# A scan with D ahead of the z group, B transposes one step early, D in two column tiles, and the first z outputs in places of their own

## What was changed

- The padded B tile btm shrinks from [128, 1024] (each head's 64 columns beside 64 zeros) to [128, 512]. D writes head p of a pair to PSUM partitions 64p to 64p+63 with a 64-column stationary tile, each matmul complete by itself, where before two 128-column matmuls were added up.
- In the scan, Bt of a step comes one step early, G of the next step stands between the Y groups, and D comes ahead of the z group. Bt of step 0 moves into the next chunk's main stage after x group 13. In step 0 the z group is ahead of Bt of step 1.
- In the tail, c1 and c2 (softplus) come ahead of the layernorm tiles N1 of the next chunk in the list.
- The z outputs of chunk 0 go to places of their own in bf, ct and eb, which are not in use then, instead of the two halves of zst; the first b waits for those stores.

```diff
 def scan_steps(m, fill):
     out = []
+    out += [("G", m, 0, 0), ("G", m, 0, 1)]
     for su in range(NSUB):
-        out += [("Bt", m, su), ("G", m, su, 0), ("G", m, su, 1)]
-        out += fill[su][0]
+        nxt = su + 1 < NSUB
         out += [("D", m, su, 0), ("D", m, su, 1)]
-        out += [("Y", m, su, j) for j in range(4)]
+        out += fill[0][0] + [("Bt", m, 1)] if su == 0 else []
+        if su > 0:
+            out += ([("Bt", m, su + 1)] if nxt else []) + fill[su][0]
+        out += [("Y", m, su, 0), ("Y", m, su, 1)] + ([("G", m, su + 1, 0)] if nxt else [])
+        out += [("Y", m, su, 2), ("Y", m, su, 3)] + ([("G", m, su + 1, 1)] if nxt else [])
         out += fill[su][1]
         if su + 2 < NSUB:
             out.append(("xt", m, su + 2))
 # main_steps
+        if kind == "x" and ot == 13 and m > 0:
+            out.append(("Bt", m - 1, 0))
 # tail_steps
-        out += [("R1", m + 1), ("N1", m + 1, 0), ("T1", m + 1, 0), ("N1", m + 1, 1),
-                ("T1", m + 1, 1)]
+        out.append(("R1", m + 1))
-    out += [("dt", m), ("c1", m), ("b", m, 0)] + gate[0]
+    n1 = [("N1", m + 1, 0), ("T1", m + 1, 0), ("N1", m + 1, 1), ("T1", m + 1, 1)]
+    out += [("dt", m), ("c1", m)] + (n1 if nxt and m > 0 else []) + [("b", m, 0)] + gate[0]
...
-    elif nxt:
+    out.append(("c2", m))
+    if m > 0 and nxt:
         out += [("N1", m + 1, 2), ("T1", m + 1, 2), ("N1", m + 1, 3), ("T1", m + 1, 3)]
...
-    out += [("c2", m), ("b", m, 1)] + gate[1]
+    out += [("b", m, 1)] + gate[1]
...
-        btm = ST("btm", [128, 1024], BF16)
+        btm = ST("btm", [128, 512], BF16)
+        def zslot(m, ot):
+            if m > 0:
+                return zst, ((8 * m + ot // 2) % 2 * 2 + ot % 2) * CH
+            t, first = ((bf, 0), (ct, 4), (eb, 8), (eb, 8))[ot // 4]
+            return t, (ot - first) * CH
 # TensorE, D
-                            mm = e.matmul(pb[:, gg * HD:(gg + 1) * HD],
-                                          btm[:, g * 256 + p * 128:g * 256 + (p + 1) * 128],
-                                          xtm[:, x0_:x0_ + HD],
-                                          start=(p == 0), stop=(p == 1))
+                            lo = g * 128 + p * 64
+                            mm = e.matmul(pb[p * 64:(p + 1) * 64, gg * HD:(gg + 1) * HD],
+                                          btm[:, lo:lo + 64], xtm[:, x0_:x0_ + HD],
+                                          start=True, stop=True)
 # ScalarE, z
-                    if k >= 2 and ot % 2 == 0:
+                    if m > 0 and ot % 2 == 0:
                         e.wait_ge(sem[f"z_st{k % 2}"], 16 * (k // 2))
-                    lo = (k % 2 * 2 + ot % 2) * CH
-                    e.activation(out=zst[:, lo:lo + CH], in_=bigbank(s)[:], func=AF.Silu
+                    zt, lo = zslot(m, ot)
+                    e.activation(out=zt[:, lo:lo + CH], in_=bigbank(s)[:], func=AF.Silu
                                  ).then_inc(sem["sz"], 1)
 # ScalarE, b
+                    if m == 0 and i == 0:
+                        for k in range(2):
+                            e.wait_ge(sem[f"z_st{k}"], 16 * 4)
```

More of the change, by code:

```diff
@@ L171, in tail_steps @@
     if not nxt:
-        out += [("xt", m, 0), ("xt", m, 1), ("wout", 3)]
+        out += [("Bt", m, 0), ("xt", m, 0), ("xt", m, 1), ("wout", 3)]
     out += [("c", m, 2)] + gate[6] + sq[6:7]
@@ L479, in sp_prog @@
                     e.wait_ge(sem["xc"], KI * m + 4 * k + 4)
-                    if n >= 2:
-                        e.wait_ge(sem[f"xc_st{n % 2}"], 16 * (n // 2))
+                    if k < 2 and m > 0:
+                        e.wait_ge(sem[f"xc_st{k}"], 16 * 2 * m)
                     e.dma_start(
@@ L490, in sp_prog @@
                     e.wait_ge(sem["sz"], KI * m + 2 * k + 2)
+                    zt, lo = zslot(m, 2 * k)
                     e.dma_start(
@@ L493, in sp_prog @@
                                     [[KI * CH, 128], [1, 2 * CH]]),
-                        in_=zst[:, n % 2 * 2 * CH:(n % 2 + 1) * 2 * CH]
+                        in_=zt[:, lo:lo + 2 * CH]
                     ).then_inc(sem[f"z_st{n % 2}"], 16)
@@ L595, in pool_prog @@
             e.memset(cp[:], 0.0).then_inc(sem["zero"], 1)
-            e.memset(btm[:], 0.0).then_inc(sem["zero"], 1)
             e.memset(onesr[:], 1.0).then_inc(sem["zero"], 1)
@@ L1090, in act_prog @@
                     if m == 0 and i == 0:
-                        e.wait_ge(sem["zero"], 5)
+                        e.wait_ge(sem["zero"], 4)
                     e.wait_ge(sem["big"], NBIG[s] + 1)
@@ L1312, in dve_prog @@
                     e.tensor_tensor(
-                        out=bass.AP(btm, 0, [[1024, 128], [256, 4], [192, 2], [1, 64]]),
+                        out=btm[:].rearrange("p (a b c) -> p a b c", a=4, b=2),
                         in0=pt[:, 0:512].rearrange("p (a b c) -> p a b c", a=4, b=2),
```

## The computation

```python
x = x + 0.5 * layernorm(x) @ sign(Wf).T
u = layernorm(x)
xi = silu(causal_conv(u @ Wx.T, kernel 4));   z = u @ Wz.T        # 2048 wide
b, c = xi @ Wb.T, xi @ Wc.T                                       # 8 heads x 64
dt = softplus(xi @ Wdt.T + b_dt);             a = -exp(log_a)     # 8 heads
# per head (state 64 x 256), over 4096 positions:
state = exp(dt * a) * state + (dt * b)[:, None] * xi[None, :]
y = c @ state + d_param * xi
yn = normalise y over (sequence, head_dim) per head, gn_w, gn_b
x = x + (yn * silu(z)) @ Wout.T
x = x + 0.5 * layernorm(x) @ sign(Wf).T
```

## The kernel as it stood

| | before |
|---|---|
| median of 3 runs | 2780.38 us |
| the profiled execution, its own time | 2776.52 us |
| its span (slowest core; cores 2755.1 to 2775.0) | 2775.0 us |
| TensorE matmul busy | 2588.1 us, 93% |
| VectorE / ScalarE / GpSimd busy | 1985.8 (72%) / 1390.0 (50%) / 556.2 us (20%) |
| mean granted TensorE clock, slowest core | 0.985 |
| chain that ended last, by engine | PE 77%, DVE 9%, DMA 6%, issue 5%, ACT 2% |

### One profiled run, no edit

One profiled execution on the slowest core, in us unless ns is written; L12 is line 12 of the kernel. 1 busy time (PEld: TensorE's weight loads), 2 busy tenths in 40 slices (PEclk: granted clock), 3 DMA queues, 4 the chain that ended last, 5 costly groups with the idle time before them and its releaser, 6 DMA issues.

```text
span 2775.0 us, 51197 instructions; the slowest of 8 cores (2755.1 to 2775.0 us)
## 1 busy us (share of the span) xinstructions
PE 2588.1 (93%) x14458; PEld 1302.2 (47%) x14728; DVE 1985.8 (72%) x3475; ACT 1390.0 (50%) x2638; POOL 556.2 (20%) x1112
## 2 busy tenths in 40 slices
PE   4799999999999999999999999999967999999999
PEld 2345454554545454554545454454534444444444
DVE  4467878787787878787787777686656766766765
ACT  3465656565565656565565656465542323323320
POOL 2122222322222222232222222231211000000000
PEclk9999999999999999999999999999988999999999
DMA  8765556656555655645554554735774667667653
GB/s 142 171 147 141 137 123 152 154 118 156 147 134 147 141 142 133 164 120 138 140 135 131 134 143 125 161 101 131 225 171 129 214 181 235 186 186 235 189 153 122
DMA packets 431234, 425.42 MB, mean 153 GB/s; under 512 B 328048, under 2 KB 361072, under 8 KB 421232
## 3 DMA queue, kind: packets, MB, share of 16 engines
q1 hardware_dynamic: 395680, 251.96, 34.5%
q0 software_dynamic: 35280, 170.18, 24.0%
HBM read 223.14 MB, written 159.38 MB: 138 GB/s over the span
## 4 chain that ended last, share of the span: by engine, by line
PE 77%; DVE 9%; DMA 6%; issue 5%; ACT 2%; SPq 0%; DVEq 0%; POOL 0%; ACTq 0%; POOLq 0%
PE pb L781 26%; PE pb L837 15%; PE pb L823 14%; PE pb L806 10%; DMA uF<-ut 3%; PE pb L915 2%; DVE acc L1231 2%; PE pb L792 2%; PE pb L919 2%; PE pb L933 1%; DVE bs L1135 1%; DVE mg L1324 1%; ACT acc L1016 1%; DMA sp_z<-zst 1%; PE pb L875 1%
## 5 line engine op out<-in xcount | busy, mean ns | idle before, releaser
L1231 DVE SCALAR_TENSOR_TENSOR acc<-xp,kfc,acc 128x512 f32<-128x512 bf16 x768 | 568.7, 750 | 151.1 <-ACT acc L1016 89.9
L781 PE MATMUL pb<-uF,wx 128*128 128x512 bf16 x1976 | 473.8, 383 | 28.2 <-DMA uF<-ut 16.8
L781 PE MATMUL pb<-uF,wz 128*128 128x512 bf16 x1994 | 474.0, 380 | 15.7 <-ACT zst L1036 12.9
L806 PE MATMUL pb<-xc,wr 128*128 128x512 bf16 x1998 | 449.9, 383 | 16.8 <-DMA wr<-sp_wbc 13.9
L823 PE MATMUL pb<-wf,xtm 128*128 128x512 bf16 x1494 | 348.0, 379 | 2.3
L781 PEld LDWEIGHTS pb<-uF,wx 128*128 128x128 bf16 x2048 | 200.4, 99 | 274.4 <-issue 42.8
L806 PEld LDWEIGHTS pb<-xc,wr 128*128 128x128 bf16 x2048 | 200.1, 99 | 256.3 <-issue 26.6
L781 PEld LDWEIGHTS pb<-uF,wz 128*128 128x128 bf16 x2048 | 197.4, 98 | 242.3 <-issue 19.1
L837 PE MATMUL pb<-wz,wx 128*128 128x512 bf16 x1002 | 224.1, 382 | 7.1 <-DVE wx L1414 5.8
L837 PE MATMUL pb<-wz,xc 128*128 128x512 bf16 x1004 | 223.7, 382 | 6.7 <-DVE xc L1414 5.6
L686 POOL TENSOR_SCALAR Sb<-S,kfc 128x512 bf16<-128x512 f32 x256 | 172.2, 690 | 275.8 <-DVE S L1371 275.8
(11 more groups left out here) (144 smaller groups left out, 3232.9 us busy)
## 6 DMA issues: line engine op xcount, KB each, us to landing
wr<-sp_wbc POOLq DMA_DIRECT2D x120, 512.0 KB, 5.1
sp_xc<-xc SPq DMA_DIRECT2D x64, 512.0 KB, 3.4
sp_z<-zst SPq DMA_DIRECT2D x128, 256.0 KB, 2.4
sp_y<-xc SPq DMA_DIRECT2D x64, 512.0 KB, 5.2
sp_x<-xb SPq DMA_DIRECT2D x16, 1024.0 KB, 4.5
wx<-sp_y POOLq DMA_DIRECT2D x8, 2048.0 KB, 11.5
wx<-sp_z POOLq DMA_DIRECT2D x8, 2048.0 KB, 10.0
xc<-sp_y POOLq DMA_DIRECT2D x8, 2048.0 KB, 10.9
```

The source lines that it names most:

```text
L781: mm = e.matmul(pb[:], w_[:, lo:lo + 128], uF[:, k * CH:(k + 1) * CH], start=(k == 0), stop=(k == KD - 1))
L806: mm = e.matmul(pb[:], wr[:, lo + k * 128:lo + (k + 1) * 128], xc[m % 2][:, k * CH:(k + 1) * CH], start=(k == 0), stop=(k == KI - 1))
L1231: e.scalar_tensor_tensor(out=acc[ot % 2][:], in0=xp[:, lo + k:lo + k + CH], scalar=cw[:, ot * 4 + k:ot * 4 + k + 1], in1=acc[ot % 2][:], o ...
```

## On the chip

Faster: a run takes 0.73% less time than it did.

| | before | after |
|---|---|---|
| median of 7 runs | 2786.05 us | 2769.14 us |
| ratio after / before | | 0.9927 (95% interval 0.9906 to 0.9949) |
| the profiled execution's span, slowest core | 2775.0 us | 2764.4 us |
| TensorE matmul busy | 2588.1 us | 2586.0 us |
| D matmuls busy | 67.1 us | 43.3 us |

The change makes the kernel 0.73% faster, 20 us of 2780; 46 us were forecast. Runs in which the cores of one die were slowed are left out of every ratio and of every mean over several runs, but not of the medians, which therefore lie higher; for one experiment, the old scan order, too few others were left for a ratio, and it is read from the cores of its undisturbed die. A second measurement on another chip gave 0.9927 as well (0.9883 to 0.9972).

A forecast was written before the change was run, and what follows sets the result against it. The prediction took TensorE, 93% busy, to bound the kernel. Its terms, D, scan waits, opening wait and late reload, summed as 2780 - 28 - 11 - 11 + 4 = 2734 us, range 2714 to 2757 us.

The forecast's parts named there:

- The term of 28 us for D: Scan: with column halves running together, D falls from 0.87 to about 0.43 us a step, 0.44 x 64 = 28 us.
- The term of 11 us for the scan's waits: Scan: z group between D and Y hides other work; about 11 of 57 us of waits ahead of Y and D go.
- The price of 4 us for the late reload of x: Scan: transposed reload has about 5.2 us instead of 8.2 before D asks, and takes 4.9; 4 us lost.
- The way to the other side named in the forecast: Scan: reload about 2 us late in two steps of each of 16 scans, 64 us, giving 2798 us; slower 0.04.
- the opening, forecast at 11 us: Opening: the one 12.9 us wait for a z store goes; 11 us counted, as weight loads may take back a little.
- The moved softplus: Tail: softplus ahead of the layernorm should move nothing, as no wait in the tail stage is large.

## Review

### Why the prediction was wrong

The forecast was 2734 us, with a range of 2714 to 2757; the direction was right, the size was more than double the measured one.

**The main cause of the measured time.** The kernel gained 0.73% (ratio 0.9927), and the places of their own for the first z tiles, alone on the kernel before, give 0.68% (ratio 0.9932). They remove one wait of 12.9 us in the opening, and the first dt matmul came 11.6 us earlier on the mean core. The rebuilt scan, from which the forecast took most of its gain, brought 5.5 us in the 15 scans and 6.7 us in the last one, and main stages and tails took 11 us back. That the rest of the change comes to nothing is a balance of two parts: with the z places and the new order but D as before, the ratio was 0.9963, so the new order cost about 0.3% and the column tiles brought about as much (the intervals overlap, but the mean of the eight cores was 2753.5 us there and 2747.1 us with the z places alone). In the 15 scans the balance reads: with the clock falls filled away, 14 of them were 21 us shorter than before (353.8 against 374.8 us on the mean core); the falls took 9 of these back, and the late load in the 15th scan 6.

**The term of 28 us for D failed: that what TensorE no longer does is time saved.** The forecast took D from 0.87 to 0.43 us a step, and counted all of it as time, since TensorE is 93% busy. Both parts of this were wrong. The overlap of the column halves was mis-sized: eight D matmuls went to 0.56 us, which makes 0.31 x 64 = 20 us. And shortening D did not shorten the step. With column tiles and the scan in its old order, a step took 5.77 us, where it had taken 5.75 us, and the 15 scans 402 us, where they had taken 401.5: TensorE's waits in the scans rose from about 46 to about 62 us, most of it ahead of Y, on VectorE's update of S. In the new order the column tiles are worth about 8 to 10 us (putting the padded D back raised the ratio from 0.9927 to 0.9963 and a scan without a fall from 25.05 to 25.6 us).

**The term of 11 us for the scan's waits failed.** The forecast counted on 11 of 57 us of waits ahead of D and Y to go, by putting the z group between D and Y. The waits of the scan rows went from 56.6 us to 53.4 us, and they changed place. That the first step would still queue behind VectorE's last convolution was foreseen; it does, until 8.6 us after the last x group in the scan read closely. What follows from it was not: D was taken out of that stretch, so TensorE was busy only 2.32 of 4.50 us in it, where it had been busy 2.84 of 4.50 in a scan before, and the granted clock then fell from 2.4 to 1.2 GHz for 3.4 us. That happened in 5 of 120 scans before and in 83 of 120 after, and a scan with a fall is 1.1 us longer. This was shown by filling the stretch with matmuls computed twice: the falls went to 9 of 120, and 14 scans a core took 353.8 us in place of 363.2, with more work. With D as before the falls stayed (41 of 60 scans on the four cores at full speed), so the column tiles do not cause them. So the falls cost about 9 us a core within the scans. They don't account for all of the missing time. Whether the slowest core gets those 9 us was not settled (the filled kernel's ratio was 0.9945); the mean core seems to: it was 26 us below the kernel before with the filling, and 21 us below with the change alone.

**The price of 4 us for the late reload of x was too small.** D of the step after next now asks about 3 us sooner for it. Before the last tail and scan, D waited 6.8 to 14.7 us in sum on the eight cores, against none in the kernel before. The largest part is one scan: the 2 MB load of z for the output stage had slid behind D in GpSimd's list and went out together with the reload, which took 12.7 us. That scan went from 26.7 to 32.8 us on the mean core; with the load put ahead again it took 26.9 us. (That kernel also had the matmuls computed twice, but with these alone the scan still took 32.8 us.) The way to the other side named in the forecast (2 us late in two steps of every scan) was the right mechanism at about a fifth of its size.

**Right, with some luck:** the opening, forecast at 11 us for a wait of 12.9, gave 11.6. Two terms that the forecast did not have cancelled. Behind the wait, which ended at about 99 us, TensorE had run at half its clock until about 104 us, and that went too: with the z places alone the opening was 14.6 us shorter. But in the profile of the change all eight cores had a granted clock of 0.81 for 11 us or more from about 68 us on, and its opening of 117.0 us is 3 us longer than the 113.8 us of its second measurement, in which the clock was full there. The moved softplus was forecast to move nothing, and the runs show no gain: the kernel that had it with the scan in its old order had tails of 750 to 756 us on its four cores at full speed, which lies within the 747 to 762 us of before.

### What to carry to other kernels

A busy share near the top over the kernel says little of a stage where another engine hands over tile by tile: before counting shorter matmuls as time, ask whether a step's length equals TensorE's own work, or whether the step would just wait longer. When work is pulled ahead of a stretch in which TensorE waits anyway, the stretch becomes emptier, and the clock may fall behind it; keep real work for that stretch (here only useless work was tried in it). And a list that all engines walk through moves DMA issues too: look at what a load now stands behind. When a change has several parts, run the smallest one alone first; here it gave the whole gain.

### What the runs showed of the hardware that was not expected

TensorE lost its clock for 3.4 us after a wait-ridden stretch of 4.5 us amid hundreds of microseconds of dense matmuls, and kept it when the stretch was filled with useless work (PEclk 0.57 and 1.00 in the third stretch). With a single wait of 12.9 us, 14.6 us went; the matmuls behind it had run at half the clock for some 5 us. Two sets of 64-column matmuls in separate column halves took less time than eight 128-column ones by a factor of 1.55, not 2. A transposing DMA of 512 KB with a median of 4.9 us took 12.7 us when a 2 MB load was issued in the same instant. And in executions of ordinary length some or all cores ran for 11 to 162 us at a granted clock of 0.81, so two profiles are best compared core by core, with their clocks.
